# Own squares weighed by two matmuls of 128 stationary columns in place of four of 64

### Which function is being tuned?

```python
x0 = xk = e                                     # (1024, 32, 16), float32
for W in (W0, W1, W2):                          # (32, 32 or 64, 64)
    xk = relu(einsum('bmd,bhd,mhk->bkd', x0, xk, W))
    outs.append(sum(xk, axis=2))
h = concatenate([concatenate(outs, axis=1), dense_ctx], axis=1)
h = maximum(h @ W_top1 + b_top1, 0.0)           # 208 -> 512
h = maximum(h @ W_top2 + b_top2, 0.0)           # 512 -> 256
y = h @ W_top3                                  # 256 -> 1
```

### What does the change do?

`w0_own` had one block of 64 columns for each quad, zero outside the quad's own 32 partitions. Each of four matmuls took one block and all of `own`, and wrote one output half and 256 of its 512 columns. Now the blocks of quads 0 and 2, and of 1 and 3, lie side by side, 128 columns, and one matmul writes both output halves for 256 columns. The number of weights, of outputs and the accumulation's other matmuls are as they were.

```diff
-        w0_own = sb("w0_own", [P, QUADS, UNITS])
+        w0_own = sb("w0_own", [P, 2, 2, UNITS])
...
             for q in range(QUADS):
-                made = nc.vector.tensor_tensor(w0_own[FIELDS * q:FIELDS * q + FIELDS, q, :],
+                made = nc.vector.tensor_tensor(w0_own[FIELDS * q:FIELDS * q + FIELDS, q % 2, q // 2, :],
                                                w0_diag_sb[FIELDS * q:FIELDS * q + FIELDS, :],
                                                own_acc[FIELDS * q:FIELDS * q + FIELDS, :], ALU.subtract)
...
             def weigh_own(c=None):
-                for q in (0, 2, 1, 3):
-                    g = q // 2
-                    at, width = (GCOLS * (q % 2), GCOLS) if c is None else (CCOLS * (2 * c + q % 2), CCOLS)
-                    to = acc[0][UNITS * g:UNITS * g + UNITS, at:at + width]
+                for q in range(2):
+                    at, width = (GCOLS * q, GCOLS) if c is None else (CCOLS * (2 * c + q), CCOLS)
                     of = own[:] if c is None else own[:, CCOLS * c:CCOLS * c + CCOLS]
-                    nc.tensor.matmul(to, w0_own[:, q, :], of, start=(q % 2 == 0), stop=False)
+                    nc.tensor.matmul(acc[0][:, at:at + width], w0_own[:, q].rearrange("p g k -> p (g k)"), of,
+                                     start=(q == 0), stop=False)
```

### What does the profiler show before the change?

The page is one execution under the profiler, slowest core; times in us unless marked ns, Lnnn a source line. Parts: engine busy times, 40 slices in busy tenths (PEclk is TensorE's granted clock), DMA queues, the critical chain, the costliest instruction groups (busy, mean ns, idle before and its releaser), DMA issues.

```text
span 626.2 us, 11764 instructions
## 1 busy us (share of the span) xinstructions
PE 610.3 (97%) x3796; PEld 264.8 (42%) x3796; DVE 582.6 (93%) x286; ACT 271.5 (43%) x1793; POOL 433.0 (69%) x262
## 2 busy tenths in 40 slices
PE   6899999999999999999999999999999999999998
PEld 2555656553333343433433334333344334344443
DVE  1589999999999999999999999999999999999994
ACT  0303020312173654817365472736538173655551
POOL 6778788888888888888888888888888870000000
DMA  6548347758749184764928367481846739183300
GB/s 198 152 144 226 107 128 255 195 97 294 227 120 292 49 259 135 210 211 121 287 60 260 121 197 226 116 295 31 264 144 198 223 102 292 55 250 130 73 14 1
DMA packets 60726, 105.81 MB, mean 169 GB/s; under 512 B 16385, under 2 KB 28018, under 8 KB 60674
## 3 DMA queue, kind: packets, MB, share of 16 engines
q1 hardware_dynamic: 48306, 97.34, 49.5%
q0 software_dynamic: 8192, 2.11, 3.7%
q10 hardware_dynamic: 4176, 5.75, 3.4%
HBM read 72.42 MB, written 2.10 MB: 119 GB/s over the span
## 4 chain that ended last, share of the span: by engine, by line
PE 90%; DVE 3%; POOL 2%; issue 2%; DMA 1%; ACT 1%; DVEq 0%
PE banks L900 58%; PE banks L873 9%; PE banks L788 9%; PE banks L769 5%; DVE prod L636 3%; POOL emb L249 2%; PE banks L919 2%; PE banks L911 2%; PE banks L799 2%; PE banks L837 1%; DMA emb<-in_table,rows_sb 1%; PE banks L927 1%; ACT squares L433 0%; DMA ids_sb<-in_ids 0%; PE banks L989 0%
## 5 line engine op out<-in xcount | busy, mean ns | idle before, releaser
L249 POOL DMA_INDIRECT emb<-in_table,rows_sb x256 | 432.5, 1690 | 77.9 <-issue 77.6
L624 DVE TENSOR_TENSOR prod<-xrep,yrep 128x2048 f32<-128x2048 f32 x207 | 458.5, 2282 | 8.8 <-PE banks L900 8.3
L900 PE MATMUL banks<-prod,w_sb 128*64 128x512 f32 x1664 | 377.1, 595 | 1.5 <-ACT y_all L497 0.8
L900 PEld LDWEIGHTS banks<-prod,w_sb 128*64 128x64 f32 x1664 | 115.2, 137 | 218.3 <-issue 203.1
L515 ACT ACTIVATE pieces_out<-y_all 128x16 f32<-128x16 f32 x800 | 159.0, 204 | 1.3
L515 ACT ACTIVATION_READ_ACCUMULATOR pieces_out<-y_all (+1 forms) x800 | 152.3, 191 | 0.0
L433 ACT ACTIVATE squares<-banks 128x1024 f32<-128x1024 f32 x60 | 58.2, 1023 | 92.8 <-PE banks L769 92.8
L873 PE MATMUL banks<-prod,w_sb 128*64 128x256 f32 x768 | 87.0, 381 | 2.5 <-DVE prod L636 1.5
L636 DVE TENSOR_TENSOR prod<-xrep,banks 128x2048 f32<-128x2048 f32 x28 | 62.1, 2278 | 12.7 <-DMA xrep<-x_scratch 12.7
L873 PEld LDWEIGHTS banks<-prod,w_sb 128*64 128x64 f32 x768 | 53.7, 137 | 34.9 <-issue 7.1
L788 PE MATMUL banks<-squares,w_sb 128*64 128x512 f32 (+1 forms) x272 | 63.7, 569 | 0.2 <-ACT squares L443 0.2
(11 more groups left out here) (54 smaller groups left out, 127.2 us busy)
## 6 DMA issues: line engine op xcount, KB each, us to landing
xrep<-x_scratch SPq DMA_DIRECT2D x112, 512.0 KB, 6.9
yrep<-y_all SPq DMA_DIRECT2D x94, 256.0 KB
xrep<-x_scratch SPq DMA_DIRECT2D x32, 256.0 KB, 5.2
emb<-in_table,rows_sb POOLq DMA_INDIRECT x256
yrep<-y_all ACTq DMA_DIRECT2D x10, 256.0 KB
yrep<-y_all SPq DMA_DIRECT2D x14, 128.0 KB
x_scratch<-emb SPq DMA_DIRECT2D x52, 32.0 KB
w_sb<-in_w ACTq DMA_DIRECT2D x2, 512.0 KB, 5.4
```

The source lines that it names most:

```text
L249: nc.gpsimd.indirect_dma_start(emb[slot][:, j * DIM:j * DIM + DIM], None, table, bass.IndirectOffsetOnAxis(ap=rows_sb[:, JS * p + j:JS * p ...
L624: nc.vector.tensor_tensor(prod[t % RING][:], xr[:, t:t + 1, :].to_broadcast([P, SS, COLS]), yr[:], ALU.mult).then_inc(prod_ready, 1)
L900: mm = nc.tensor.matmul(to[UNITS * c:UNITS * c + UNITS, :], w[:, t, s, :], prod[t % RING][:, s, HALF * c:HALF * c + HALF], start=(t == 0 a ...
```

### How fast was the old version?

| what | value |
|---|---|
| time, median of 3 runs | 627.39 us (627.17 to 628.18) |
| the profiled execution: its own time, its span | 628.04 us, 626.2 us |
| TensorE matmul busy | 610.3 us (97%), 3796 instructions |
| TensorE weight loads | 264.8 us (42%), 3796 instructions |
| VectorE busy | 582.6 us (93%), 286 instructions |
| ScalarE busy | 271.5 us (43%) |
| GpSimd busy | 433.0 us (69%) |
| chain that ended last | TensorE 90%, VectorE 3%, GpSimd 2% |

### What happened to the run time?

Run time went up by 1.6%.

The changed kernel takes 637.51 us (636.95 to 638.61, 6 runs) against 627.66 us before (627.17 to 628.22, 6 runs): a ratio of 1.0158, 95% interval 1.0147 to 1.0169. It is slower by 9.9 us, about twice what was forecast, and outside the range.

A forecast was written before the change was run, and what follows sets the result against it. The prediction took TensorE to bound the kernel in the steady stretch: streaming unchanged, shape changes adding 15 x 0.3 = 4.5 us, the first tile's groups a little more or nothing, giving 631.8 us, range 628.9 to 634.3.

The forecast's parts named there:

- TensorE sets the pace: Steady stretch: TensorE busy all 74.26 us of two tiles, VectorE 72.79; whatever changes in TensorE's queue goes into the time.
- The wide matmuls stream no faster: Own squares: four instructions of twice the width stream as long as eight narrow ones, 0.86 us, 0.99 at most.
- two changes of shape: Entering and leaving the wide own squares between 64-column matmuls: 0.15 to 0.37 us a tile, likely 0.3, over fifteen tiles.
- the pair sums' excess: Pair sums take 1.08 us for 0.86 of streaming, so about 0.2 on entering a wide shape, only partly sure.
- The sum ends with the changes of shape: Whole kernel: fifteen tiles at 0.3 us make 4.5 us; the first tile's half-size groups add a little or nothing.
- a small gain: Rival in TensorE's queue: fewer instructions give back some 0.05 us a tile, 626.7 us; 0.07 for faster by over 0.2%.

### Why the prediction had the direction right and the size wrong

**TensorE sets the pace, so what its queue gains or loses goes into the time.** Right. Its longer queue came through in full: with no gap the changed kernel was 5.3 us slower, 15 tiles of 0.35 us.

**The wide matmuls stream no faster.** Right. Four instructions of 128 stationary columns need what eight of 64 did, because the 64-column matmuls for the two output halves had run side by side: 0.86 us for all eight, 107 ns each. In the changed kernel the wide ones follow each other at 0.21 us, twice that, and the four take 1.06 us with the way in.

**What is added is two changes of shape, at 0.15 to 0.37 us a tile, likely 0.3.** Right in kind, at the upper end in size. Entering cost 0.20 us and leaving 0.15. The estimate read from the pair sums' excess (0.2) fitted and was discounted without need: 5.3 us where the prediction summed 4.5. The 0.20 on entering fits the first wide weight load, 189 ns, which is no longer recorded ahead of its matmul, but no run parts the load from the change of shape itself; with the own squares moved right behind the pair sums, which are as wide but only 32 rows deep, it still cost 0.20 us, and only one leaving of 0.15 us was saved (1.6 us over eleven tiles). The Trainium skill, "TensorEngine Tiling (Array Packing)", Key Properties, says that changing the tiling mode drains TensorE, and the tiles of one mode load and multiply beside each other. The trace agrees with both: 0.35 us for the way in and out, and eight narrow instructions in 0.86 us, the time of four wide ones without their way in.

**The sum ends with the changes of shape.** This is the step that failed. The prediction took fewer instructions as worth nothing, or a small gain, and had no term for where the instructions lie. Fewer of them moved TensorE's loop in its instruction stream: six groups of own squares ahead of the loop lost eight instructions each (four matmuls and four loads), 48 in all, and the four groups in the loop another 32. When the queue jumped back the loop's code was then fetched again: 32 packets of 16 KB on the instruction queue in place of 23. TensorE idled 3.26 us, and the granted clock, at the higher level until then, was at the lower one for part of the following 5.6 us, where sixteen product instructions took 5.59 us in place of 3.43. Together 5.4 us in the profiled run, and the sum had nothing for them.

The main cause of the miss is thus code placement, that is, where the loop's instructions lie in TensorE's instruction stream, and it is shown from both sides. The changed kernel with 32 one-column warm-up matmuls ahead, all else equal, lost the gap, fetched 23 packets of code as before in place of 32, and took 633.9 us in place of 637.5, 5.5 us above the kernel before of its chip in place of 9.9. The unchanged kernel with 76 such matmuls ahead got the gap (2.16 us) and 33 packets, and took 631.9 us beside 628.4, with own squares of the old form. The changed kernel with TensorE's loop written out, its work unchanged, had no gap and took 633.7 us, 5.3 above the kernel before of its chip. The 9.9 us are so 5.3 us of shapes and about 4 to 5 us of the jump: 637.51 less the 5.3 is 632.2, against 627.66 before, leaves 4.5; in the profiled run, one of the slower ones at 638.22 us, the gap and the clock behind it cost 5.4.

The profile names a product of VectorE as what ended the gap. That reading falls. In the same trace VectorE stood still for 2.48 us right behind the gap until TensorE freed a place, so the ring of four was full of finished products; and with the loop written out, the same products from a VectorE whose own loop was kept did not make TensorE wait there.

The Trainium skill, "Runtime: NRT & Kernel Launch", Instruction fetch mechanics, says that TensorE's instruction memory holds 2048 instructions and is a first in, first out store refilled in blocks of 256 (16 KiB), and that a taken branch whose target isn't in the current window of two pages waits for a fetch. An estimate by that page's figures makes the memory eight blocks (2048 / 256). The traces agree on the packets of 16 KB, and on a jump that waits: three packets came at the gap in the kernel after. On the window of two pages they differ: the kernel before jumped back to the start of a loop of more than six blocks with no packet from 306 to 457 us, and no gap. The measurement decides. The size is from the trace: two tiles of the kernel before have 416 matmul and 413 load records, so its loop of four tiles has about 1,660 instructions, 6.5 blocks, without the register and wait instructions, and whether it touches seven or eight depends on where it begins. That it was seven before and eight after is the reading that fits all six kernels that kept the jump (the two compared, and four with the loop moved). The traces don't show the block borders themselves, nor why a loop that reaches into an eighth block should not be held where eight have room. With 48 matmuls ahead of the unchanged kernel the longer time came in six of ten runs, which fits a loop that ends close to such a border, but that too is argued and not shown.

### What carries over to other kernels?

Narrow matmuls that write different column groups already share the array; merging them into a wide one saves instructions and no streaming, and costs a change of shape on each side, here 0.20 us in and 0.15 out. Ahead of a long loop, here of about 1,660 instructions, a change of the instruction count, even a saving, may decide whether the jump back has to wait for a fetch; compare the instruction queue's packets and look at the jump before a time difference is put down to the edit. An idle gap attributed to data is tested by moving the code without touching the data, and by looking whether the engine that makes the data stood waiting for a free place at that moment.

### What did the runs show of the hardware that was not expected?

- A loop of TensorE that ran twice jumped back without any fetch of code in one placement (23 packets on q8) and fetched nine or ten packets again in another (32 and 33), at 2.16 to 3.85 us of standing still.
- The same placement can go both ways from run to run, by the times: 627.5 to 629.5 us four times and 633.4 to 635.8 us six times for one program.
- A gap of about 3 us in TensorE's work was followed by a granted clock below 1.00: 0.70 over 5.60 us in the changed kernel, when it had been 1.00 up to there. The lower level cost about two thirds of what the gap itself did (2.16 us beside 3.26).
- Six blocks more of straight code (29 packets in place of 23) were fetched without a gap, with the loop written out.
- Going from 32 by 128 to 128 by 128 matmuls cost 0.20 us, as much as coming from 128 by 64.
